# Vector-engine order in the odd slots of a pipelined transformer tower, and four unread products on TensorE

### Which function is being tuned?

```python
h = take(tok_weight, x)                                   # 8 x 256 x 128
h = h + attention(layernorm(h))                           # 8 heads, 32 slices
# inside attention, per sequence and head
w   = softmax((x @ Wx.T + bx) @ Wslice.T / temperature)   # tokens to slices
st  = (fx.T @ w) / (sum(w) + 1e-5)                        # slice tokens
out = (softmax(st Wq (st Wk).T / 8) @ (st Wv)) back through w, @ Wout.T
# feed-forward: product keys
s0, s1 = unit(q0) @ unit(keys0).T, unit(q1) @ unit(keys1).T   # 64 scores each
sc0, ix0 = top_k(s0, 16); sc1, ix1 = top_k(s1, 16)
fs, pos  = top_k(sc0[:, None] + sc1[None, :], 16); fi = (ix0[:, None] + ix1[None, :])[pos]
h = h + sum(gelu(h2 @ down[fi]) * softmax(fs) @ up[fi])       # h2 = layernorm(h)
```

### Which lines change?

In odd slots that have both attention and scatter work (i = 2 to 6, five slots), VectorE runs the keys and the weight sums ahead of the clamp; four of the eight first maxima stay ahead of the residual and four go behind its statistics; the comparison `candlt` goes behind the normalized tokens. In every odd slot with attention (i = 1 to 6), TensorE issues four 128 x 512 bf16 products into `pB`, which nothing reads, between `att_st` and `att_uv`; `keep_running` is already called in the first slots of the kernel before.

```diff
--- before.py
+++ after.py
@@ -701,12 +701,14 @@
                 V.tensor_scalar(candc[:, :, :], cand[:, :, :].bitcast(F32), LEAST, None,
                                 ALU.max).then_inc(S["clamp"], 1)
 
-            def first_pairs(tl):
-                dv.wait_ge(row_parts, 1)
-                dv.wait_ge(S["clamp"], tl + 1)
-                for h in range(H):
+            def first_pairs(tl, h0=0, h1=H):
+                if h0 == 0:
+                    dv.wait_ge(row_parts, 1)
+                    dv.wait_ge(S["clamp"], tl + 1)
+                for h in range(h0, h1):
                     last = V.max(win[:, h, 0:8], candc[:, h, :])
-                last.then_inc(S["wfirst"], 1)
+                if h1 == H:
+                    last.then_inc(S["wfirst"], 1)
 
             def second_pairs(tp, h0, h1):
                 dv.wait_ge(row_parts, 1)
@@ -842,18 +844,23 @@
                     half_norms(t0)
                 if early:
                     weight_sum(kk, tp)
-                if list_on and k == 1:
+                keys_first = att and sc_on and k == 1
+                if list_on and k == 1 and not keys_first:
                     clamp_pairs(tl)
-                if list_on and k == 1:
                     first_pairs(tl)
                 if late_on:
                     keys_of(kk, t1)
                 if pair_on and not early:
                     weight_sum(kk, tp)
+                if keys_first:
+                    clamp_pairs(tl)
+                    first_pairs(tl, 0, H // 2)
                 if att and k == 1:
                     att_residual(b)
                     query_stats(b)
-                if list_on and k == 1:
+                if keys_first:
+                    first_pairs(tl, H // 2, H)
+                if list_on and k == 1 and not keys_first:
                     mark_pairs(tl)
                 if att and k == 0:
                     att_norms(b)
@@ -870,6 +877,8 @@
                     mark_pairs(tl)
                 if next_on and k == 1:
                     next_tokens(i, k)
+                if keys_first:
+                    mark_pairs(tl)
                 if mix_on and k == 1 and not held(on):
                     result(kk, tm, i - 3 + k)
 
@@ -1203,6 +1212,7 @@
                 if att and k == 1:
                     att_st(b)
                 if att and k == 1:
+                    keep_running(pB, 4)
                     att_uv(b, t0)
                 if late_on:
                     if q_on:
```

### What does the profiler show before the change?

How to read it: one execution, slowest core, us unless ns; L and a number is a source line. 1 busy time by engine, 2 the same in 40 slices (tenths; PEclk the granted TensorE clock), 3 DMA queues, 4 the chain that set the end, 5 groups by cost and what they waited for, 6 DMA issues and landing times.

```text
span 417.4 us, 8549 instructions
## 1 busy us (share of the span) xinstructions
PE 286.3 (69%) x2726; PEld 215.1 (52%) x2731; DVE 328.9 (79%) x1454; ACT 173.7 (42%) x376; POOL 295.2 (71%) x380
## 2 busy tenths in 40 slices
PE   1978986886686876687668876887667674532351
PEld 0555663654465665566556755665556554432240
DVE  2789339355879989998999899979998899899830
ACT  1031235234235644464446445645464347251430
POOL 4666188594967886879597969895989799764400
PEclk9999998756889869886988589768996886765675
DMA  5201000000000001100110011001100010100111
GB/s 118 61 25 27 0 2 3 1 0 2 1 2 13 2 2 19 21 1 4 20 19 0 0 19 19 0 0 19 19 0 1 18 20 1 20 5 16 20 20 25
DMA packets 25522, 5.89 MB, mean 14 GB/s; under 512 B 19604, under 2 KB 24981, under 8 KB 25494
## 3 DMA queue, kind: packets, MB, share of 16 engines
q1 hardware_dynamic: 24148, 4.10, 5.6%
q0 software_dynamic: 512, 1.05, 1.0%
q10 hardware_dynamic: 834, 0.40, 0.4%
HBM read 3.44 MB, written 2.10 MB: 13 GB/s over the span
## 4 chain that ended last, share of the span: by engine, by line
DVE 34%; PE 28%; POOL 18%; issue 11%; ACT 6%; DMA 2%; DVEq 0%; POOLq 0%
PE pQ L1118 4%; DVE best L681 4%; POOL cand L367 3%; POOL q_rs L398 3%; DVE key L746 3%; DVE ohlb L800 3%; ACT ohl L1303 3%; DVE ohw L792 3%; PE pS L1123 3%; DVE best L676 2%; POOL keym L436 2%; DVE win L708 2%; PE pT L1105 2%; POOL q_rn L420 2%; DVE win L715 2%
## 5 line engine op out<-in xcount | busy, mean ns | idle before, releaser
L1105 PE MATMUL pT<-ohl,ohw 128*32 128x64 f32 x1024 | 49.4, 372 | 37.0 <-ACT ohl L1303 37.0
L1105 PEld LDWEIGHTS pT<-ohl,ohw 128*32 128x32 f32 x1024 | 43.9, 178 | 41.8 <-issue 28.1
L436 POOL TENSOR_TENSOR keym<-key,keylt 128x1024 f32<-128x1024 f32 x16 | 37.6, 2352 | 38.0 <-DVE keylt L685 38.0
L420 POOL TENSOR_TENSOR q_rn<-q_ss,mhalf_c 128x16 f32<-128x16 f32 x16 | 46.7, 2916 | 0.8 <-DVE q_ss L735 0.7
L1303 ACT ACTIVATE ohl<-ohlb 128x1024 f32<-128x1024 bf16 x32 | 32.0, 1046 | 33.7 <-DVE ohlb L800 33.7
L398 POOL TENSOR_TENSOR q_rs<-q_ss,mhalf_c 128x8 f32<-128x8 f32 x16 | 32.2, 2016 | 10.9 <-DVE q_ss L731 10.9
L681 DVE MAX8 best<-keym 128x8 f32<-128x64 f32 x256 | 35.5, 210 | 0.3 <-issue 0.3
L676 DVE MAX8 best<-key 128x8 f32<-128x64 f32 x256 | 33.9, 210 | 0.0
L367 POOL TENSOR_TENSOR cand<-rel 128x128 int32<-128x128 int32 (+4 forms) x80 | 32.4, 441 | 1.3
L1150 PE MATMUL pS<-kb,q_nT 64*128 64x128 f32 x256 | 23.3, 333 | 14.4 <-DVE q_r L741 13.3
L1150 PEld LDWEIGHTS pS<-kb,q_nT 64*128 64x128 f32 x256 | 19.8, 232 | 18.4 <-DVE q_r L741 15.6
(11 more groups left out here) (226 smaller groups left out, 806.0 us busy)
## 6 DMA issues: line engine op xcount, KB each, us to landing
scratch<-sct SPq DMA_DIRECT2D x64, 16.0 KB, 1.9
wacc<-scratch SPq DMA_DIRECT2D x16, 64.0 KB, 1.8
out_dram<-res SPq DMA_DIRECT2D x16, 64.0 KB, 1.6
wqT_sb<-ffn_wqT_dram ACTq DMA_DIRECT2D x1, 256.0 KB
wx_sb<-wx_dram SPq DMA_DIRECT2D x1, 256.0 KB
h_all<-tok_dram,ids_sb POOLq DMA_INDIRECT x16, 2.7
wout_sb<-woutT_dram SPq DMA_DIRECT2D x1, 256.0 KB
wfxT_sb<-wfxT_dram SPq DMA_DIRECT2D x1, 256.0 KB
```

The source lines that it names most:

```text
L420: G.tensor_tensor(q_rn[:, :], q_ss2[:, :], mhalf_c[:, :], ALU.pow).then_inc(F["rn"], 1)
L436: G.tensor_tensor(keym[:, :, :], key[:, :, :], keylt[:, :, :], ALU.mult).then_inc(S["mask"], 1)
L1105: last = T.matmul(pT[32 * j:32 * j + 32, c * GRP * LO:(c + 1) * GRP * LO], ohw[:, :, first:P:P // GRP], ohl[:, :, first:P:P // GRP].rearra ...
```

### How long did it take before?

| what | value |
|---|---|
| time, median of 3 runs | 417.88 us (413.66 to 420.89) |
| profiled execution, its own time and its span | 419.28 us, 417.4 us |
| busy: VectorE (DVE) / GpSimd (POOL) / TensorE (PE) / ScalarE (ACT) | 328.9 / 295.2 / 286.3 / 173.7 us |
| chain that ended last, by engine | DVE 34%, PE 28%, POOL 18%, issue 11%, ACT 6%, DMA 2% |
| mean granted clock of TensorE | 0.814 |
| one VectorE instruction of `key` (x16) | 1301 ns |
| 512-column bf16 product in the chain, at clock 1.00 (L958 at 222.50) | 0.22 us |
| VectorE idle ahead of: `x` L725, `candc` L701, attention maximum L649 | 6.8, 5.6, 5.0 us in all |

### Did it help?

Change in run time: +0.9%.

| | before | after |
|---|---|---|
| median of 22 runs each | 418.29 us (413.66 to 421.47) | 420.31 us (416.96 to 424.64) |
| ratio to before, 95% interval | 1 | 1.009 (1.0064 to 1.0116) |
| span of the profiled execution | 417.4 us | 418.5 us |
| five laps: tokens of the slot ahead of the five changed ones to those of the last | 207.49 us | 211.71 us |

What follows compares the result with a forecast made beforehand. VectorE, close to full in odd slots, was taken to carry the chain of waits. Five slots save 0.15 us each (0.8) if the clock falls, 0.7 (3.5) if it holds; likeliest about 2 us, giving 415.8 us, range 410.5 to 420.5.

Steps and rivals of the forecast that it cites:

- The residual comes sooner: VectorE, odd slots: it could reach the residual about 0.8 us sooner; with TensorE's product unmoved the gain is some 0.15 us.
- Filling the wait for the candidates with the keys costs nothing, and behind the residual only VectorE's wait for GpSimd grows, by 0.2 us: VectorE, odd slots: keys fill the 0.29 us candidate wait; the 0.90 us wait ahead of the tokens grows about 0.2 us.
- The products fit into the wait: TensorE, odd slots: four products cost about 0.9 us and fit in a 1.02 us wait for ScalarE.
- A clock that holds gives the full gain of 0.7 us: TensorE, stretch with the scores: products keeping 2.4 GHz let the residual take the full 0.7 us; half a chance.
- The named way to be slower: TensorE: products at the lower clock last 1.8 us, hold the attention product 0.8 us back in six slots; about 422.5 us.

### Why was the prediction wrong?

The kernel was forecast to be half a per cent faster, and it is 0.9% slower (ratio 1.009, 1.0064 to 1.0116).

**Main cause.** The keys, put ahead of the clamp, run on VectorE while GpSimd builds the candidate sums, and hold those up: 2.61 to 2.63 us instead of 1.55 to 1.57 in all five changed slots. It is one of the five sums that waits, the one that starts with the keys: 1.35 us instead of 0.30. GpSimd's list is in order, so the scaling of the unit queries ends about a microsecond late, and behind it stands the token deviation that the next slot's tokens wait for. With only the keys and the weight sums behind them put back behind the clamp, and all else of the change kept, the kernel took 415.12 us, 0.9961 of the kernel before (0.9911 to 1.0011). With the keys left ahead, but the token deviation moved in front of that scaling on GpSimd, the ratio was 1.0008 (0.9967 to 1.0049). The Trainium skill, in "SBUF — State Buffer", section "Who interferes with whom", says that a VectorE instruction with two inputs in SBUF contends with a GpSimd instruction that reads SBUF. The trace agrees: the keys read two tiles in SBUF, and the sum that started beside them ended just behind them, a microsecond late.

**What made it worse: the clock.** The second step is TensorE's. In two of the five slots, with the products in place, the clock was at 2.4 GHz through the scatter, so that TensorE was done early, and then it sat idle for 1.8 us until the late tokens came. Behind the idle time the granted clock over the query was 0.71, and VectorE waited 1.55 us for the query sums. These two laps were 43.3 us where the kernel before had 41.4. With five more unread products at the end of the five slots, the one slot in which the clock had stayed up like this had its query at 1.00, no lap was above 41.94 us, and the ratio was 1.0033 (0.9991 to 1.0076). That interval still overlaps the one of the change, and the laps are those of one profiled execution of each kernel, so the course is seen but the size of this part is not settled.

Point by point:

- *The residual comes sooner: right.* Counted from the start of `base` in the same slot, it started 5.56 us later on average instead of 6.14 in the two profiled executions, 0.58 us sooner; 0.15 to 0.7 had been said. VectorE did idle there, 0.32 to 0.45 us in three of the five slots, for TensorE's product.
- *Filling the wait for the candidates with the keys costs nothing, and behind the residual only VectorE's wait for GpSimd grows, by 0.2 us: wrong, the step that failed.* That wait grew by 0.74 us, from 0.90 to 1.64 on average. The sum took GpSimd's trip as fixed, with only the work of VectorE over it changed; over a fixed trip a longer wait would not even have made the tokens later. But the trip from residual to tokens itself grew from 2.99 to 3.69 us, so the 0.58 us were lost again, and 0.1 more. GpSimd had waited merely 0.35 to 0.54 us for the statistics in these slots, so a delay of 1.06 us in its list could not stay hidden. The trace of before had the price: the even slots, where the keys already ran beside the candidate sums, showed them at 2.53 to 2.62 us.
- *The products fit into the wait: mostly right.* In four of the five changed slots they took 0.81 us in the records, which hold three of the four, and left 0.16 us of the wait or a little more; in one they ran at the lower clock, 1.49 us, and left none.
- *A clock that holds gives the full gain of 0.7 us: right for the residual, wrong for the time.* It held through the attention mix (the attention's product behind the scores) and the scatter in two of the five slots, and there the residual came 0.81 and 0.94 us sooner, counted as above. But in both all but 0.1 us of the gain went in the late tokens, and the fall only moved to the query at the head of the next slot, where VectorE waits for TensorE. In the other three the clock was 0.50 over the mix, as in all five before. Over the profiles of all the kernels here, the clock was 1.00 at the start of this mix in 8 of 25 of these slots with the products and in none of 15 without; a chance of one half had been given. The products by themselves, in the old order, gave a ratio of 1.0103 (1.0043 to 1.0163), and one of the profiled laps shows a fall over the query, behind 1.97 us of idle time; not all of that loss is explained by it. In the order with the keys behind the clamp they made no difference: 0.9961 with them, 0.9958 (0.9913 to 1.0004) without.
- *The named way to be slower, products at the lower clock that hold the attention product back in six slots:* not the cause. It was seen in two of the six, one of them among the five changed slots, and that lap was 41.93 us where the kernel before had 42.01. With the products alone in the old order it was more frequent: the attention product came 0.37 to 0.72 us late in three of the five slots.

The new order without the products gave 1.006 (1.0009 to 1.011). The shares of the two causes don't add up, since in the changed kernel the idle time came from late tokens and an early scatter together, and how large each is alone is known only to about half a per cent. The clock also fell at other places from one profile to the next, not all of them explained.

### What carries over to other kernels?

Before an instruction is moved into another engine's idle time, look at what GpSimd runs at that moment: here a VectorE instruction that reads two tiles made a GpSimd sum of 0.30 us last 1.35, and another slot of the same trace already showed it. An engine that waits only 0.4 us for its input is 0.4 us away from setting the pace, and its whole list up to that wait has to be in the sum. Before TensorE is given work that only keeps its clock up, look at what it waits for next: here, where that came late, the clock fell one stage later, in a place that mattered more.

### What did the runs show of the hardware?

VectorE and GpSimd slowed each other in both directions, by amounts that were not expected of instructions this short. In every slot of the eight profiles in which the keys (1.21 to 1.43 us) started during GpSimd's five candidate sums, just one of the sums, the first to start beside them, was long, 1.25 to 1.40 us instead of some 0.3. The comparison `candlt`, while it ran beside the token deviation, had stretched GpSimd's first instruction of it (128 x 2 elements) to 0.53 to 0.63 us; with maxima there instead, it took 0.20 to 0.25 us. The tokens on VectorE took 0.94 to 0.96 us beside GpSimd's scaling in four of the five slots and 0.34 to 0.35 without (1.11 and 0.42 in the first). And TensorE's clock, at 1.00 (2.4 GHz) up to an idle stretch of 1.8 us, was 0.71 over the 5.8 us behind it, so part of them ran at 1.2 GHz; up to an idle stretch of 1.25 us in another kernel it was 1.00 and stayed at 1.00 over the query behind it. Why it fell at the other places is open.
